# Another order of the loop's work on ScalarE and VectorE in a gated cross-attention block

## The diff under test

On ScalarE the high half of the next step's weight piece no longer stands between the exponentials and the softmax weights of a step: the last piece of a step stands ahead of its exponentials, the first of two behind the output halves of the step before. On VectorE the rotation's sum now stands ahead of the low half of the attention output. The rotation and halves of key pair 1 leave the prologue for step 0, those of pairs 2 and 3 go to steps 2 and 3 (the buffers of the rotation now go by an order `TURNS` of their own); the low half of the piece of queries 3 enters the prologue, and one weight load is issued before the loop. On TensorE, in the last steps, parts of the output projection with k = 0 are put behind weighted values and parts with k = 1; the order of two pieces of Wo is changed with them.

```diff
-WO_ORDER = (0, 1, 2, 3, 4, 5, 8, 6, 9, 10, 7, 11, 12, 13, 14, 15)
+WO_ORDER = (0, 1, 2, 3, 4, 5, 8, 9, 6, 10, 7, 11, 12, 13, 14, 15)
...
+TURNS = [("k", 0), ("q", 0), ("q", 1), ("k", 1), ("q", 2), ("q", 3), ("k", 2), ("q", 4), ("k", 3)
+         ] + [("q", i) for i in range(5, NS)]
+TURN = {name: u for u, name in enumerate(TURNS)}
+K_TURN_STEPS = {0: 1, 2: 2, 3: 3}
...
-            return [n for n in range(PLACE["q", 3], B0) if split_step(n) == step]
+            return [n for n in range(PLACE["k", 2], B0) if split_step(n) == step]
...  ScalarE, prologue
-            swap_halves("k", 1)
             k_high(0)
             piece_high(PLACE["q", 2])
-            k_high(1)
             swap_halves("q", 0)
+            piece_high(PLACE["q", 3])
             q_high(0)
-            piece_high(PLACE["q", 3])
             swap_halves("q", 1)
...  ScalarE, loop
                     tanh(s)
+                if s in K_TURN_STEPS:
+                    swap_halves("k", K_TURN_STEPS[s])
                 if s + 1 < NS:
                     q_high(s + 1)
-                if s in (2, 3):
-                    k_high(s)
-                for n in pieces_split_in(s)[1:]:
+                for n in pieces_split_in(s)[-1:]:
                     piece_high(n)
                 if s < NS:
                     exponentials(s)
-                for n in pieces_split_in(s + 1)[:1] if s < LAST else ():
-                    piece_high(n)
+                if s in K_TURN_STEPS:
+                    k_high(K_TURN_STEPS[s])
                 if s < NS:
                     weights_high(s)
                 if s + 2 < NS:
                     swap_halves("q", s + 2)
-                if s in (1, 2):
-                    swap_halves("k", s + 1)
                 if 2 <= s < NS + 2:
                     o_high(s - 2)
+                for n in pieces_split_in(s + 1)[:-1] if s < LAST else ():
+                    piece_high(n)
...  VectorE, prologue
-            rope("k", 1)
-            rope_sum("k", 1)
             piece_low(PLACE["q", 2])
-            k_low(1)
             rope("q", 0)
             rope_sum("q", 0)
             q_low(0)
+            piece_low(PLACE["q", 3])
...  VectorE, loop
                     q_low(s + 1)
-                if s in (2, 3):
-                    k_low(s)
+                if s in K_TURN_STEPS:
+                    rope("k", K_TURN_STEPS[s])
+                    rope_sum("k", K_TURN_STEPS[s])
...
+                if s in K_TURN_STEPS:
+                    k_low(K_TURN_STEPS[s])
                 if s < NS:
                     weights_low(s)
                 if s + 2 < NS:
                     rope("q", s + 2)
+                    rope_sum("q", s + 2)
                 if 2 <= s < NS + 2:
                     o_low(s - 2)
-                if s + 2 < NS:
-                    rope_sum("q", s + 2)
-                if s in (1, 2):
-                    rope("k", s + 1)
-                    rope_sum("k", s + 1)
...  TensorE, last steps
             out_projection(1, 1)
-            out_projection(0, NS - 4)
             weighted_values(NS - 3)
             out_projection(1, 2)
-            out_projection(0, NS - 3)
+            out_projection(0, NS - 4)
             out_projection(1, 3)
             weighted_values(NS - 2)
             out_projection(1, 4)
-            out_projection(0, NS - 2)
+            out_projection(0, NS - 3)
             weighted_values(NS - 1)
             out_projection(1, 5)
+            out_projection(0, NS - 2)
             out_projection(0, NS - 1)
```

More of the change, by code:

```diff
@@ L60, in weight_stream @@
 def weight_stream():
-    order = [("v", i) for i in range(DC // CPP)] + [("k", 0), ("k", 1)] + [("q", i) for i in range(3)]
-    for i in range(3, NS):
+    order = [("v", i) for i in range(DC // CPP)] + [("k", 0), ("k", 1)] + [("q", i) for i in range(4)] + [("k", 2)]
+    for i in range(4, NS):
         order.append(("q", i))
-        if i < 5:
-            order.append(("k", i - 1))
+        if i == 4:
+            order.append(("k", 3))
         elif i % 2 == 1 and i < NS - 1:
@@ L387, in swap_halves @@
             def swap_halves(matrix, i):
-                r = ORDER[matrix, i]
+                r, u = ORDER[matrix, i], TURN[matrix, i]
                 lo, hi = slice(0, P // 2), slice(P // 2, P)
                 act.wait_ge(proj_done, r + 1)
-                at_least(act, turned, r - 1)
-                nc.scalar.activation(rb[lo, r % 2, :], rope_bank(r)[hi, :], ACT.Copy)
-                nc.scalar.activation(rb[hi, r % 2, :], rope_bank(r)[lo, :], ACT.Copy).then_inc(swapped, 1)
+                at_least(act, turned, u - 1)
+                nc.scalar.activation(rb[lo, u % 2, :], rope_bank(r)[hi, :], ACT.Copy)
+                nc.scalar.activation(rb[hi, u % 2, :], rope_bank(r)[lo, :], ACT.Copy).then_inc(swapped, 1)
             def k_high(j):
-                r = ORDER["k", j]
-                act.wait_ge(turned, r + 1)
+                u = TURN["k", j]
+                act.wait_ge(turned, u + 1)
                 nc.scalar.activation(k_s[:, HPP * j:HPP * j + HPP, 0, :],
-                                     ra[:, r % 2, :].rearrange("p (h t) -> p h t", h=HPP), ACT.Copy).then_inc(k_hi, 1)
+                                     ra[:, u % 2, :].rearrange("p (h t) -> p h t", h=HPP), ACT.Copy).then_inc(k_hi, 1)
             def xt_high(n):
@@ L408, in q_high @@
             def q_high(s):
-                r = ORDER["q", s]
-                act.wait_ge(turned, r + 1)
+                u = TURN["q", s]
+                act.wait_ge(turned, u + 1)
                 at_least(act, logits_done, s - 1)
-                nc.scalar.activation(q_s[:, s % 2, 0, :], ra[:, r % 2, :], ACT.Copy).then_inc(q_hi, 1)
+                nc.scalar.activation(q_s[:, s % 2, 0, :], ra[:, u % 2, :], ACT.Copy).then_inc(q_hi, 1)
             def tanh(s):
@@ L589, in rope @@
             def rope(matrix, i):
-                r = ORDER[matrix, i]
+                u = TURN[matrix, i]
                 two, wide = "p (h t) -> p h t", [P, HPP, S]
-                src, a, b = (v.rearrange(two, h=HPP) for v in (rope_bank(r), ra[:, r % 2, :], rb[:, r % 2, :]))
-                dve.wait_ge(swapped, r + 1)
+                src, a, b = (v.rearrange(two, h=HPP)
+                             for v in (rope_bank(ORDER[matrix, i]), ra[:, u % 2, :], rb[:, u % 2, :]))
+                dve.wait_ge(swapped, u + 1)
                 nc.vector.tensor_tensor(a, src, cos.unsqueeze(1).broadcast_to(wide), ALU.mult).then_inc(rope_a, 1)
@@ L598, in rope_sum @@
             def rope_sum(matrix, i):
[L599 to L602, removed]
+                u = TURN[matrix, i]
+                dve.wait_ge(rope_a, u + 1)
+                dve.wait_ge(rope_b, u + 1)
+                nc.vector.tensor_tensor(ra[:, u % 2, :], ra[:, u % 2, :], rb[:, u % 2, :], ALU.add).then_inc(turned, 1)
             def k_low(j):
@@ L606, in k_low @@
                 heads = slice(HPP * j, HPP * j + HPP)
-                nc.vector.tensor_tensor(k_s[:, heads, 1, :], ra[:, ORDER["k", j] % 2, :].rearrange("p (h t) -> p h t", h=HPP),
+                nc.vector.tensor_tensor(k_s[:, heads, 1, :], ra[:, TURN["k", j] % 2, :].rearrange("p (h t) -> p h t", h=HPP),
                                         k_s[:, heads, 0, :], ALU.subtract).then_inc(k_lo, 1)
@@ L611, in q_low @@
                 dve.wait_ge(q_hi, s + 1)
-                nc.vector.tensor_tensor(q_s[:, s % 2, 1, :], ra[:, ORDER["q", s] % 2, :], q_s[:, s % 2, 0, :],
+                nc.vector.tensor_tensor(q_s[:, s % 2, 1, :], ra[:, TURN["q", s] % 2, :], q_s[:, s % 2, 0, :],
                                         ALU.subtract).then_inc(q_lo, 1)
@@ L857, in project @@
                         before = max(k for k in range(r) if ROPE_BANKS[k] == ROPE_BANKS[r])
-                        pe.wait_ge(rope_a, before + 1)
+                        pe.wait_ge(rope_a, TURN[PROJECTIONS[before]] + 1)
                     if ROPE_BANKS[r] in (2, 3):
@@ L921, in out_projection @@
                 if p == 0 and k == 0:
-                    pe.wait_ge(rope_a, ROPE_BANKS.index(3) + 1)
+                    pe.wait_ge(rope_a, TURN["q", 4] + 1)
                 if p == 0 and k == 1:
```

## The computation

```python
def _L0_xattn_ref(query, key, value, ...):     # 256 tokens, width 1024, 32 q heads, 8 kv heads of 128
    q = apply_rope((query @ Wq).reshape(b, t, 32, 128))
    k = apply_rope((key @ Wk).reshape(b, t, 8, 128))
    v = (value @ Wv).reshape(b, t, 8, 128)
    logits = 30 * tanh(einsum('btkgd,bTkd->bkgtT', q, k) * ATTN_MULT / 30)
    weights = softmax(where(mask, logits, -1e30))
    attn = einsum('bkgtT,bTkd->btkgd', weights, v).reshape(b, t, 4096)
    return attn @ Wo

x = x + tanh(g_xattn) * _L0_xattn_ref(layernorm(x), ctx, ctx, mask, Wq, Wk, Wv, Wo)
x = x + tanh(g_ffn) * _L0_ffn_ref(layernorm(x), ...)   # dense 1024x1024 and 8 gated rank-16 experts
```

## The kernel as it stood

| what | value |
|---|---|
| median of the runs | 333.11 us |
| profiled execution: time / span of its slowest core | 332.77 us / 331.0 us |
| busy share PE / DVE / ACT | 90% / 74% / 64% |
| TensorE granted clock, mean of this core | 0.964 |
| PE busy in 130-150, 150-170, 170-190, 190-210 us | 19.70, 19.25, 19.25, 19.25 of 20 us |
| PE busy in 230-250 and 250-270 us, granted clock | 17.60 at 0.92, 18.04 at 0.83, of 20 us |
| high half of a weight piece, ACT L379 | 1,899 ns, x40 |
| low half of a weight piece, DVE L542 | 2,063 ns, mean of x49 |
| softmax exponentials of a step, in the chain | 2.06 us |
| softmax weights' high halves of a step, ACT L439 x4 | 1.69 us |
| 1 MB weight load, issue to landing, median | 8.9 us |

### Its profile

How to read it: one execution, slowest core, us unless ns; L and a number is a source line. 1 busy time by engine, 2 the same in 40 slices (tenths; PEclk the granted TensorE clock), 3 DMA queues, 4 the chain that set the end, 5 groups by cost and what they waited for, 6 DMA issues and landing times.

```text
span 331.0 us, 4999 instructions; the slowest of 8 cores (319.9 to 331.0 us)
## 1 busy us (share of the span) xinstructions
PE 296.7 (90%) x1954; PEld 191.5 (58%) x1954; DVE 243.4 (74%) x339; ACT 213.3 (64%) x360; POOL 9.7 (3%) x12
## 2 busy tenths in 40 slices
PE   4998989799987699999999999974995999989996
PEld 1443877588865467775676667741531444445565
DVE  1656989688497889798887997988665343997441
ACT  3544584795868888898898888988755052821100
POOL 0000100000000000000000000000000000016100
PEclk9899999599999999999999999996996999999999
DMA  7998686308585674957938749479385548800011
GB/s 170 321 258 305 240 316 223 124 3 197 164 245 104 244 190 75 274 161 162 270 111 265 213 82 285 142 176 276 99 270 118 208 143 345 339 5 0 2 63 63
DMA packets 43095, 59.99 MB, mean 181 GB/s; under 512 B 34752, under 2 KB 35392, under 8 KB 37824
## 3 DMA queue, kind: packets, MB, share of 16 engines
q1 hardware_dynamic: 43072, 59.68, 60.6%
HBM read 50.24 MB, written 1.05 MB: 155 GB/s over the span
## 4 chain that ended last, share of the span: by engine, by line
ACT 25%; DVE 23%; DMA 20%; PE 14%; issue 12%; SPq 4%; ACTq 0%; POOL 0%; DVEq 0%
DMA raw<-w_pieces 20%; ACT e_s L429 7%; ACT p_s L439 6%; DVE w_s L542 6%; ACT w_s L379 6%; PE psum L822 5%; PE psum L824 4%; PE psum L823 4%; DVE ra L602 4%; DVE ra L595 3%; DVE rb L596 3%; ACT rb L394 2%; ACT rb L393 2%; DVE e_s L629 2%; DVE p_s L647 2%
## 5 line engine op out<-in xcount | busy, mean ns | idle before, releaser
L542 DVE SCALAR_TENSOR_TENSOR w_s<-raw,w_s 128x2048 f16<-128x2048 f32 (+2 forms) x49 | 100.9, 2063 | 18.7 <-ACT w_s L373 9.6
L379 ACT ACTIVATE w_s<-raw 128x2048 f16<-128x2048 f32 x40 | 75.8, 1899 | 26.8 <-DMA raw<-w_pieces 26.8
L822 PE MATMUL psum<-xt_s,w_s 128*128 128x256 f16 x256 | 70.7, 276 | 5.0 <-DVE w_s L542 5.0
L823 PE MATMUL psum<-xt_s,w_s 128*128 128x256 f16 x256 | 70.6, 276 | 0.0
L824 PE MATMUL psum<-xt_s,w_s 128*128 128x256 f16 x256 | 70.5, 275 | 0.0
L822 PE MATMUL psum<-w_s,o_s 128*128 128x512 f16 x128 | 50.5, 394 | 13.9 <-DVE o_s L542 13.9
L823 PE MATMUL psum<-w_s,o_s 128*128 128x512 f16 x128 | 50.5, 395 | 0.0
L824 PE MATMUL psum<-w_s,o_s 128*128 128x512 f16 x128 | 50.5, 395 | 0.0
L647 DVE SCALAR_TENSOR_TENSOR p_s<-e_s,esum,p_s 128x256 f16<-128x256 f32 x64 | 26.8, 480 | 15.2 <-ACT p_s L439 15.2
L429 ACT ACTIVATE e_s<-e_s,row_bias 128x256 f32<-128x256 f32 x64 | 31.6, 494 | 3.0 <-DVE e_s L629 3.0
L822 PEld LDWEIGHTS psum<-w_s,o_s 128*128 128x128 f16 x128 | 12.9, 101 | 32.2 <-issue 19.1
(11 more groups left out here) (111 smaller groups left out, 486.9 us busy)
## 6 DMA issues: line engine op xcount, KB each, us to landing
raw<-w_pieces SPq DMA_DIRECT2D x40, 1024.0 KB, 8.9
raw<-w_pieces SPq DMA_DIRECT2D x7, 512.0 KB, 9.5
x_s<-x SPq DMA_DIRECT2D x1, 1024.0 KB, 19.6
ctx_raw<-ctx_t SPq DMA_DIRECT2D x3, 256.0 KB, 9.7
out_x<-x_s SPq DMA_DIRECT2D x3, 256.0 KB, 2.1
ag_raw<-gate_a SPq DMA_DIRECT2D x1, 548.0 KB, 4.7
raw<-w_pieces SPq DMA_DIRECT2D x2, 256.0 KB, 5.8
bt_raw<-b_up SPq DMA_DIRECT2D x1, 512.0 KB, 5.5
```

Source lines behind the costliest of these rows:

```text
L379: nc.scalar.activation(piece(n, 0), raw[:, n % NRAW, :], ACT.Copy, scale=WS).then_inc(w_hi, 1)
L542: nc.vector.scalar_tensor_tensor(low, src, scale, high, ALU.mult, ALU.subtract).then_inc(low_set, 1)
L822: mm(dst, st_hi, mv_hi, start=start, stop=False)
L823: mm(dst, st_hi, mv_lo, start=False, stop=False)
```

## Forecast, written ahead of the run

TensorE, nearly full, bounds the loop's middle; ScalarE and VectorE, coupled through waits, set the pace at both ends. 333.1 - 3 (start) - 1.5 (prologue) - 5 (end) + 1 (middle) = 324.6; predicted 325 us, range 317 to 333.

## Measured

Run time went down by 4.2%.

The changed kernel takes 319.14 us (median of 4 runs, 317.02 to 320.90) against 333.59 us for the kernel before beside it: ratio 0.9578, 95% interval 0.9474 to 0.9683. Timed again in the experiments it took 319.4 against 334.7 us, ratio 0.9521 (0.9447 to 0.9595).

The account below looks back on a forecast made before the run.

Parts of the forecast that it names:

- Late loads ahead of the weights hold the softmax: Loop ends: weight loads of 8 to 9 us stand right ahead of the softmax weights; the change takes that wait out.
- Prologue, 1.5 us for key pair 1: Before the first logits: four VectorE operations of about 0.60 us leave, the work returns in step 0; 1.5 us gained.
- Start of the loop, 3 us: At 90 to 110 us: 4.6 us of TensorE's idle time can be recovered, of which 3 us were taken.
- End of the loop, 5 us: At 210 to 230 us: of 6.7 us TensorE idle time, 5 us gained, clock included.
- The 6.3 us hole: Loop end: TensorE's longest single wait for attention output halves, of 13.9 us in all; the new order fills it with ready work.
- Middle of the loop, plus 1 us: Even middle: a pair of steps goes from 21.95 to 22.1 us, costing 1 us in all.
- One-piece steps grow by 0.8 us: Strongest counter-case: ScalarE's work serialises in one-piece steps, 0.8 us more over some 12 steps, giving 335 us; no own chance.

## Looking back

### Why the prediction was right, and where it was off

**The main cause.** Before the change, ScalarE copied the next weight piece between the exponentials and the softmax weights of a step. Where that piece's load was late, ScalarE stood still with finished exponentials: 4.03 us in step 1, 1.23 in step 2 and 3.75 in step 15 on the slowest core. The softmax weights, their transpose and the loads queued behind the transpose all came later, and TensorE stood idle behind them, at 90 to 110 and at 248 to 252 us. With only ScalarE's place of the piece moved, in the kernel before, the time fell from 334.5 to 324.0 us (ratio 0.970, 0.961 to 0.979), some 10 of the 14 to 15 us.

Where each part gains is seen in the start of the softmax weights. Medians of the cores, us; the last column has cores 4 to 7 alone:

| stretch | before | ScalarE's place alone | changed | changed, TensorE's order put back |
|---|---|---|---|---|
| weights of step 0 to step 4 | 52.4 | 47.4 | 47.6 | 47.6 |
| step 4 to step 14 | 109.8 | 111.1 | 109.1 | 109.1 |
| step 14 to step 15 | 12.7 | 9.3 | 10.3 | 10.1 |
| step 15 to the end of the core | 81.1 | 81.8 | 78.9 | 81.5 |

ScalarE's place alone gives as much as the whole change between steps 0 and 4 and between steps 14 and 15, and nothing behind step 15; what is won there goes when TensorE's order is put back. That the waits for loads are most of it shows core by core. Between steps 0 and 4 ScalarE waited 1.73 to 5.26 us for them before the change, and each core gained its own wait plus 1.4 to 1.7 us. Moving the copy itself, 1.9 us long, out of the path may explain that rest at the start of the loop; no run shows it by itself.

The changed kernel covers the same waits in more than one way. With ScalarE's place alone put back in it, the time stayed at 319.0 against 319.4 us: the wait of step 1 is covered by one load that is issued ahead of the loop, and that of step 15 by TensorE's new order, with which TensorE had other work. Place and early load put back together gave 321.6 us; the wait in step 1 came back at up to 4.42 us, but the time is not clear of the noise. Place and TensorE's order put back together gave 326.7 us, where the order alone put back gave 323.7.

The Trainium skill, page "TensorE: Matmul & The Clock Gate", section "Architectural detail: the array is 16× 32×32, not 1× 128×128", states that ScalarE's and VectorE's queues are strictly first in, first out. The trace agrees: nothing of what stood behind the copy that waited 4.03 us started before it.

**Point by point.** The forecast was 325 us, range 317 to 333, faster by over 2% at 0.56. Measured were 319.1 and 319.4 us: in the range, and nearly twice the gain forecast.

- "Late loads ahead of the weights hold the softmax": right, and the main cause, as above.
- Prologue, 1.5 us for key pair 1: about the size seen, but not its doing. The median core started the weights of step 0 at 69.7 us before and at 67.4 and 68.1 us in two executions of the changed kernel. With key pair 1 put back into the prologue, TensorE's hole of 2.85 us at 57 to 60 us returned, but step 0 started at 68.3 us and the time rose by 0.5 us only, 319.9 against 319.4.
- Start of the loop, 3 us: undersized. From step 0 to step 4 the cores gained 3.2 to 6.8 us, the median 4.8. The forecast took TensorE's idle time at 90 to 110 us, 4.6 us, as all that could be won; 110 to 130 us had another 1.4 us, and on the slowest core ScalarE's waits for the two late loads alone were 5.3 us.
- End of the loop, 5 us: the mechanism was half right and the place wrong. The 6.3 us hole was to be filled with work that is ready. It stayed, at 6.1 us: it stands at the output projection of step 11, between the logits of steps 14 and 15, which the diff does not move. What vanished was the second hole, 4.36 us at 247.6 to 252.0, and the lower clock behind it. From the weights of step 14 to those of step 15 the slowest core gained 4.1 us, the median 2.3, and after them 2.6 and 2.2. So the size came out near the 5 us, by another way than forecast.
- The part behind step 15 was not foreseen: with the last weighted values ahead of more of the output projection, the feed-forward loads start 14.2 instead of 17.6 us behind the last softmax weights. With TensorE's order alone put back the kernel took 323.7 us.
- Middle of the loop, plus 1 us: the wrong sign, by a small amount. A pair of steps went from 21.95 to 21.82 us. ScalarE's place alone made it 22.2, so the sum's direction was right for that part, but the other parts more than gave it back: with the place put back a pair took 21.75. Key pair 1, the early load and TensorE's order leave the 21.82 as it is when each is put back, so VectorE's earlier rotation sum is what is left to explain it; it was not run by itself.
- "One-piece steps grow by 0.8 us": did not happen, as the 21.82 us for a pair show.

**The metric is the slowest core, and late loads weigh most there.** In the profiled execution before, the cores end between 319.9 and 331.0 us, though all run the same program: the first waited 2.9 us for late loads ahead of its weights in all, the last 9.0 us. In the executions that are compared here the slowest core ended 8.7 to 13.1 us behind the fastest before the change and 3.1 to 8.5 us after it. So the median core gained 12 us and the slowest of each execution 12 to 15. The forecast worked on one core and did not ask which core is slowest and why.

**Still open.** What TensorE's order is worth alone in the kernel before (0.981, 0.956 to 1.007); why step 0 starts at other times on other cores, 64.9 to 69.2 us in one execution of the changed kernel; and VectorE's rotation sum.

### What to carry to other kernels

In a list that an engine works off in order, put what waits for a transfer behind what other engines wait for, even where the transfer is usually in time: the copy of a piece for the next step belongs behind the results of this one. Judge the parts of such a change by adding each alone as well as by taking each out: parts that cover the same wait look worthless one by one (319.0 against 319.4 us) while one of them alone brings two thirds of the gain. And bound what can be won over the whole stretch that waits, on the core that waits longest: here 4.6 us of idle time stood in one window, and that core gained 6.8 us between steps 0 and 4.

### What the hardware showed that was not expected

- A long hole of TensorE is paid again in clock. In the changed kernel, on core 3, nothing runs from 215 to 220 us, and then the clock is granted at 0.50. On every core the hole of 6.1 us is followed by a window of 5 us at 0.50 to 0.66:

```profile
215.00:220.00 5.00, 0.00 (x0) 0.00 (x0) 3.83 (x8) 4.94 (x8) 0.00 (x0) 0.88 1.04 335
220.00:225.00 5.00, 4.42 (x11) 1.61 (x12) 4.35 (x4) 5.00 (x11) 0.00 (x0) 0.50 0.94 260
225.00:230.00 5.00, 5.00 (x26) 2.35 (x24) 4.72 (x9) 4.31 (x8) 0.00 (x0) 0.94 0.08 34
```

  From 220 to 225 us 11 matmuls ran, of 25 in a full window of this part. The Trainium skill, page "TensorE: Matmul & The Clock Gate", section "What's actually happening", gives this clock gate two levels, 1.2 and 2.4 GHz. The trace of this core agrees, with 0.50 and 1.00 where a window lies wholly in one.
- A shorter hole may cost clock or not. In one execution of the kernel before, cores 4 and 7 have the same hole of 2.85 us at 57 to 60 us, after full work. Behind it the first is granted 0.50 and does 24 matmuls, the other 1.00 and does 43:

```profile
60.00:65.00 5.00, 5.00 (x24) 3.57 (x25) 2.65 (x6) 3.83 (x6) 0.00 (x0) 0.50 0.19 69
60.00:65.00 5.00, 4.63 (x43) 4.17 (x44) 2.57 (x7) 3.83 (x5) 0.00 (x0) 1.00 0.25 105
```

- A weight load of 1 MB takes 8.6 us in the median, but the first one of the feed-forward part that is issued behind the smaller loads took 13.19 us on the slowest core of the changed kernel. Late loads fall on other cores in other executions: in step 1 core 0 waited 1.73 us in the kernel before and 4.46 us in the kernel with TensorE's order alone changed, whose start is the same.
